# Two layers on 8 cores: paced weight loads, rounding on GpSimd, scan products grouped by shape

### Which function is being tuned?

```python
# layer 0: gated delta rule (16 heads, keys 64, values 128)
x = hidden * rsqrt(mean(hidden**2) + EPS) * norm_w
q = silu(causal_conv4(x @ q_w.T)); k = silu(causal_conv4(x @ k_w.T)); v = silu(causal_conv4(x @ v_w.T))
beta = sigmoid(x @ b_w.T); g = -exp(A_log) * softplus(x @ a_w.T + dt_bias)
k = normalised(k - mean(k)); q = normalised(q) * 64**-0.5
for t in range(T):
    S = S * exp(g_t); v_new = (v_t - k_t @ S) * beta_t
    S = S + outer(k_t, v_new); o_t = q_t @ S
o = rmsnorm(o) * o_norm_w * silu(x @ g_w.T)
x = layernorm(hidden + o @ o_proj_w.T @ out_proj_w.T)
x = layernorm(x + quant4(x @ Hadamard) @ ternary(weight).T)
# layer 1: attention over a band of 257, then a ternary-weight FFN
x = layernorm(x + local_attention(x @ Wq + bq, x @ Wk + bk, x @ Wv + bv))
wq = clip(round(w * scale), -1, 1) / scale            # w_gate, w_up, w_down: 1024 x 4096 each
x = layernorm(x + (silu(aq(x) @ wq_gate) * (aq(x) @ wq_up)) @ wq_down)
```

### What was edited?

There are three independent parts. (1) The q, k, v and gate weights, which were loaded by one DMA each (q by two), come in pieces: q in four, and k, v and the gate in 20 pieces of 2048 columns, each issued when TensorE has finished one more channel tile; the loads of the 4-bit layer's weight are threaded into the same loop. (2) The scaling and rounding of a piece of FFN weight moves from VectorE to GpSimd, which then also issues its store and the next load. (3) In the scan, the four ramp products of the decays come ahead of the decay products, and the sixteen products of q with the state (64 rows) ahead of the sixteen with the correction (128 rows).

```diff
 def pa_pool(G):
-        G.wait_ge(*ldx[1](1))
-        G.dma_start(out=qkvw_t["q"][:, 0:1024], in_=d_qw[:, 0:1024]).then_inc(*wpa["q0"].done())
-        G.wait_ge(*ldx[8 % 3](8))
-        G.dma_start(out=qkvw_t["q"][:, 1024:8192], in_=d_qw[:, 1024:8192]).then_inc(*wpa["q"].done())
-        G.wait_ge(*ldx[(NT - 1) % 3](NT - 1))
-        for n, d in (("k", d_kw), ("v", d_vw)):
-            G.dma_start(out=qkvw_t[n], in_=d[:, :]).then_inc(*wpa[n].done())
-        G.dma_start(out=gw_t, in_=d_gw[:, :]).then_inc(*w_gate.done())
-        G.wait_ge(*stg.end())
-        for n in range(16):
...
+        G.wait_ge(*ldx[0](0))
+        piece("q", d_qw, 0, 1024, "q0")
+        G.wait_ge(*ldx[13 % 3](13))
+        piece("q", d_qw, 1024, 1024, "q1")
+        G.wait_ge(*ldx[15 % 3](15))
+        piece("q", d_qw, 2048, 2048)
+        piece("q", d_qw, 4096, 4096)
+        paced = [("k", d_kw, o) for o in range(0, 8192, 2048)] + [("v", d_vw, o) for o in range(0, 16384, 2048)] + [
+            ("g", d_gw, o) for o in range(0, 16384, 2048)]
+        n = 0
+        for jj in range(1, 24):
+            G.wait_ge(*PE["pa"]("pj", jj, 1))
+            if jj <= len(paced):
+                piece(*paced[jj - 1], 2048)
+            if jj == 3:
+                G.wait_ge(*stg.end())
+            while n < 16 and jj >= (n + 2 if n < 11 else n + 5):
...
 def decays(a):
             for i in range(4):
                 bank_free(T_, "E", a, i)
                 T_.matmul(bank("E", a, i), idb, ramp.unsqueeze(1).broadcast_to([128, 4, 128]), start=True, stop=False)
+            for i in range(4):
                 for q in range(4):
...
 def ps_tensor(T_):
                 for i in range(4):
-                    T_.wait_ge(*ac("out", "U", r, i))
                     bank_free(T_, "O", r, i)
...
-                        p, hh = (4 * i + q) % 8, 4 * i + q
+                        p = (4 * i + q) % 8
                         T_.matmul(bank("O", r, i)[:, hs(q, 128)], qg_t[r % 2][ps_, hs(p, 128)],
-                                  s_t[r % 2][ps_, hs(p, 128)], start=True, stop=False)
+                                  s_t[r % 2][ps_, hs(p, 128)], start=q == 0, stop=False)
+                for i in range(4):
+                    T_.wait_ge(*ac("out", "U", r, i))
+                    for q in range(4):
+                        hh = 4 * i + q
                         mm = T_.matmul(bank("O", r, i)[:, hs(q, 128)], bt_t[:, hs(hh, 128)], u_t[:, hs(hh, 128)],
-                                       start=False, stop=True)
+                                       start=False, stop=q == 3)
                     mm.then_inc(*pe.done("O", r, i))
 def mb_pool(G):
-        for i in range(len(W_TERN)):
-            G.wait_ge(*ac("w8", i))
-            G.dma_start(out=W_DST[W_TERN[i][0]][:, wcols(i)], in_=w8_t[i % 2]).then_inc(*stw8[i % 2].done(i))
-            if i + 3 < len(W_TERN):
-                load(i + 3)
+        G.wait_ge(*VE["mb"]("winv"))
+        for i in range(len(W_TERN) + 1):
+            if i < len(W_TERN):
+                w = W_TERN[i][0]
+                G.wait_ge(*ldwr[i % 3](i))
+                G.tensor_scalar(wr_t[i % 3], wr_t[i % 3], thr_t[:, w:w + 1], M23, OP.mult,
+                                OP.add).then_inc(*POOL.done("wy", i))
+            if i:
+                G.wait_ge(*ac("w8", i - 1))
+                G.dma_start(out=W_DST[W_TERN[i - 1][0]][:, wcols(i - 1)],
+                            in_=w8_t[(i - 1) % 2]).then_inc(*stw8[(i - 1) % 2].done(i - 1))
+                if i + 2 < len(W_TERN):
+                    load(i + 2)
 def mb_act(S):
-                S.wait_ge(*ve("wy", i))
+                S.wait_ge(*POOL("wy", i))
 def mb_vector(V):
-        def rounds(s, n):
...
-            rounds(s, 0)
...
-            rounds(s, 1)
-            rounds(s, 2)
```

More of the change, by code:

```diff
@@ L268, in program @@
     stq = [sig(f"qkv_stored{i}", 16) for i in range(3)]
-    wpa = {n: sig(f"w_{n}_loaded", 16) for n in ("q0", "q", "k", "v", "ab")}
+    wpa = {n: sig(f"w_{n}_loaded", 16) for n in ("q0", "q1", "q", "k", "v", "ab")}
     signs = sig("sign_rows")
@@ L338, in pa_pool, with piece @@
-        G.dma_start(out=gw_t, in_=d_gw[:, :]).then_inc(*w_gate.done())
-        G.wait_ge(*stg.end())
-        for n in range(16):
[L341 to L348, removed]
+        def piece(n, d, o, w, key=None):
+            G.dma_start(out=(gw_t if n == "g" else qkvw_t[n])[:, o:o + w],
+                        in_=d[:, o:o + w]).then_inc(*(w_gate if n == "g" else wpa[key or n]).done())
@@ new lines, in pa_pool @@
+        G.wait_ge(*ldx[0](0))
[15 more added lines that the diff above has]
+            while n < 16 and jj >= (n + 2 if n < 11 else n + 5):
+                i = n % 8
+                if n >= 11:
+                    G.wait_ge(*ac("fq", i - 3))
+                elif n >= 3:
+                    G.wait_ge(*ac("fa", n - 3))
+                if jj < 3:
+                    break
+                G.dma_start(out=xt_t[n % 3], in_=d_ffw[:, i * 1024:(i + 1) * 1024]).then_inc(*ldf[n % 3].done(n))
+                if n >= 11:
+                    G.dma_start(out=s_fq[(i - 3) * 128:(i - 2) * 128, :], in_=xs_t0[(i - 3) % 2]).then_inc(*st_fq[(i - 3) % 2].done(i - 3))
+                n += 1
+            if jj == 17:
+                G.memset(ga_t, 1.0).then_inc(*signs.done())
+                G.memset(gb_t, -1.0).then_inc(*signs.done())
@@ L351, in pa_pool @@
             G.dma_start(out=s_fq[i * 128:(i + 1) * 128, :], in_=xs_t0[i % 2]).then_inc(*st_fq[i % 2].done(i))
-        G.wait_ge(*PE["pa"]("pj", 15, 1))
-        G.memset(ga_t, 1.0).then_inc(*signs.done())
-        G.memset(gb_t, -1.0).then_inc(*signs.done())
         G.wait_ge(*ve("finv"))
@@ L399, in pa_tensor @@
         project(0, 3)
-        T_.wait_ge(*wpa["q"].end())
+        T_.wait_ge(*wpa["q1"].end())
         T_.wait_ge(*xnf_done(NT - 2))
@@ L418, in pa_tensor @@
         for jj in range(2, 32):
-            if jj in (8, 16):
+            if jj in (2, 8, 16):
                 T_.wait_ge(*wpa[chan(jj)[0]].end())
@@ L828, in ps_pool @@
                                 OP.mult).then_inc(*po.done("kd", l))
+            if l == NT - 1:
+                po.mark("scan_end")
             for dst, src, cs in casts[l:l + 1] if 0 <= l else ():
@@ L1331, in scan_over @@
         stage_over(E, "ps")
-        E.wait_ge(*POOL.end())
+        E.wait_ge(*POOL("scan_end"))
         for b in (0, 1):
@@ L1672, in mb_vector @@
         V.tensor_tensor(c3[:, :, 1], uc_t[:, 8:16], c3[:, :, 0], OP.subtract).then_inc(*ve.done())
-        rounds(0, 0)
-        rounds(0, 1)
-        rounds(0, 2)
         for s in range(1, NT + 3):
```

### Where does the old version spend its time?

One profiled execution on the slowest core, in us unless ns is written; L12 is line 12 of the kernel. 1 busy time (PEld: TensorE's weight loads), 2 busy tenths in 40 slices (PEclk: granted clock), 3 DMA queues, 4 the chain that ended last, 5 costly groups with the idle time before them and its releaser, 6 DMA issues.

```text
span 2684.9 us, 57040 instructions; the slowest of 8 cores (2659.1 to 2684.9 us)
## 1 busy us (share of the span) xinstructions
PE 2166.0 (81%) x21828; PEld 1255.8 (47%) x21828; DVE 1508.1 (56%) x2045; ACT 1293.4 (48%) x1791; POOL 340.5 (13%) x340
## 2 busy tenths in 40 slices
PE   3778968888888888655777877783699999999997
PEld 2333446555656555533445545552344444444443
DVE  3679966555555555424566666651455555555553
ACT  4478877667766667432433333320233333333331
POOL 0000123213213113101211111110000000000000
PEclk7889987877777777667888889996799999999999
DMA  7953533453553564769666667656111212212111
GB/s 193 171 197 126 99 113 115 140 159 101 150 149 111 132 167 118 164 192 246 215 203 191 210 203 218 209 156 192 51 40 40 79 40 56 62 40 79 32 40 40
DMA packets 278358, 351.70 MB, mean 131 GB/s; under 512 B 205648, under 2 KB 207056, under 8 KB 270544
## 3 DMA queue, kind: packets, MB, share of 16 engines
q1 hardware_dynamic: 241120, 168.66, 23.1%
q0 software_dynamic: 30064, 129.06, 17.8%
q10 hardware_dynamic: 6912, 50.33, 6.0%
HBM read 264.89 MB, written 86.32 MB: 131 GB/s over the span
## 4 chain that ended last, share of the span: by engine, by line
PE 41%; DVE 23%; issue 13%; DMA 11%; ACT 10%; POOL 2%; SPq 1%; DVEq 1%; ACTq 0%; POOLq 0%
PE banks L1935 8%; PE banks L1922 8%; DVE cv_sb L532 5%; PE banks L885 4%; PE banks L862 3%; PE banks L1464 3%; DMA s_q<-post_sb 2%; PE banks L984 2%; PE banks L982 2%; DMA wr_sb<-wu 2%; POOL es_sb L813 1%; DMA wr_sb<-wd 1%; DMA xt_sb<-xtok 1%; DMA wr_sb<-wg 1%; PE banks L874 1%
## 5 line engine op out<-in xcount | busy, mean ns | idle before, releaser
L1922 PE MATMUL banks<-tg_sb,xqT_sb 128*128 128x512 fp8e4 x1024 | 243.2, 381 | 26.2 <-ACT g_sb L2001 26.2
L532 DVE SCALAR_TENSOR_TENSOR cv_sb<-pre_sb,convs_sb,cv_sb 128x2048 f32<-128x2048 f32 x96 | 225.7, 2351 | 44.8 <-ACT cv_sb L446 35.0
L1922 PE MATMUL banks<-tu_sb,xqT_sb 128*128 128x512 fp8e4 x1024 | 242.0, 380 | 0.0
L1935 PE MATMUL banks<-td_sb,hT_sb 128*128 128x512 fp8e4 x1024 | 228.1, 382 | 7.3 <-DMA hT_sb<-h_sb 7.3
L2096 DVE SCALAR_TENSOR_TENSOR h_sb<-banks,xs_sb,g_sb 128x512 bf16<-128x512 f32 x128 | 94.5, 748 | 190.7 <-ACT g_sb L2001 134.1
L2001 ACT ACTIVATE g_sb<-banks,xs_sb 128x512 bf16<-128x512 f32 x128 | 84.6, 685 | 181.3 <-PE banks L1922 141.9
L1563 ACT ACTIVATE w_sb<-wr_sb 128x1024 fp8e4<-128x1024 f32 x96 | 98.1, 1052 | 151.7 <-DVE wr_sb L1636 92.7
L1922 PEld LDWEIGHTS banks<-tg_sb,xqT_sb 128*128 128x128 bf16 x1024 | 97.2, 98 | 146.5 <-issue 37.0
L1935 PEld LDWEIGHTS banks<-td_sb,hT_sb 128*128 128x128 bf16 x1024 | 100.0, 98 | 126.7 <-issue 10.6
L1922 PEld LDWEIGHTS banks<-tu_sb,xqT_sb 128*128 128x128 bf16 x1024 | 100.2, 98 | 120.9 <-issue 0.2
L885 PE MATMUL banks<-gw_sb,xnb_sb 128*128 128x512 bf16 x512 | 142.6, 430 | 12.0 <-DVE vb_sb L1205 10.3
(11 more groups left out here) (289 smaller groups left out, 4372.1 us busy)
## 6 DMA issues: line engine op xcount, KB each, us to landing
wf_sb<-wg ACTq DMA_DIRECT2D x16, 1024.0 KB, 5.4
wf_sb<-wu ACTq DMA_DIRECT2D x16, 1024.0 KB, 5.5
wf_sb<-wd ACTq DMA_DIRECT2D x16, 1024.0 KB, 7.6
wr_sb<-wg POOLq DMA_DIRECT2D x32, 512.0 KB, 5.9
wr_sb<-wu POOLq DMA_DIRECT2D x32, 512.0 KB, 5.2
wr_sb<-wd POOLq DMA_DIRECT2D x32, 512.0 KB, 5.5
xt_sb<-xtok SPq DMA_DIRECT2D x16, 512.0 KB, 5.6
xt_sb<-ffw POOLq DMA_DIRECT2D x16, 512.0 KB, 4.3
```

The costliest lines, as they stand in the source:

```text
L532: V.scalar_tensor_tensor(cv, pre[:, i:i + T], convs_t[:, jj * 4 + i:jj * 4 + i + 1], cv, OP.mult, OP.add).then_inc(*ve.done("cv", jj))
L1922: mm = T_.matmul(pb[bank], xqT_t[c % 2][:, k * 128:(k + 1) * 128], t[:, o:o + 512], start=(k == 0), stop=(k == NCH - 1))
L1935: mm = T_.matmul(pb[4 + half], hT_t[:, k * 128:(k + 1) * 128], td_t[:, o:o + 512], start=(k == 0), stop=(k == 31))
```

### How long did it take before?

| what | us |
|---|---|
| measured, median of 3 | 2685.15 (2680.3 to 2687.25) |
| the profiled execution's own time / span of its slowest core | 2686.51 / 2684.9 |
| busy: TensorE, VectorE, ScalarE, GpSimd | 2166.0, 1508.1, 1293.4, 340.5 |
| median from issue to landing of `xt_sb<-xtok`, 512 KB | 5.6 |
| the same of `wr_sb<-wg`, 512 KB | 5.9 |
| TensorE's granted clock, 200 to 630, 700 to 1240, 1320 to 1780 us | 0.85, 0.74, 0.91 of full speed |

### What was predicted before the run?

Three limits hold TensorE: VectorE's taps in the first stage, TensorE's own chain in the scan, VectorE's roundings and load waits in the weight stage; 2685 - 33 - 48 - 20 = 2584 us, 8 in 10 between 2545 and 2630.

### Faster or slower?

New time over old: 0.9611, so faster.

The changed kernel takes 2582.3 us (median of 4 runs, 2576.88 to 2633.39) against 2686.07 us before: a ratio of 0.9611, with a 95% interval of 0.958 to 0.9642. In some runs, here the one of 2633.39 us, the cores of one die are slower; medians count all runs, but ratios, and the differences in us given with them, leave such runs out. The profiled execution took 2586.9 us, its slowest core 2585.2 us.

What follows compares the result with a forecast made beforehand.

Steps and rivals of the forecast that it cites:

- Paced weight loads: forecast 33 us: First stage, until about 360 us: small paced pieces, one 1 MB load per 7.4 us of taps, save 33 us.
- 10 and 23 had been counted: First stage: 10 us from the activation load stretched to 17.80 us, 23 from the q store stretched to 46.56 us.
- Scan products by shape: forecast 48 us: Scan, about 360 to 1180 us: grouping saves 4.4 us a step, 3 of them counted in 16 steps, 48 us.
- the decay products save another half microsecond: Scan: grouping the decay products saves half a microsecond, on top of the output products' gain, within the 4.4 us.
- a part comes back in waits for copies: Scan: TensorE loses part of its saving to waits for copies, so 3 of the 4.4 us count.
- the 3.9 that were counted: Scan: grouped output products need about 2.2 us where the step read took 6.15 us.
- the waits for the correction's copies that were to fall away: Scan: once grouped, half of the 32 output products no longer wait for the correction's copies.
- Rounding on GpSimd: forecast 20 us: Weight and mixing stage, about 1180 to 1800 us: VectorE loses 96 roundings and their load waits; 1.3 us per step, 20 us.
- the 2.3 us worked out from an operation with two inputs: Weight stage: one GpSimd rounding takes about 2.3 us, from GpSimd's 4648 ns for twice the elements.
- I let ScalarE's wait take most of the gain back: Weight stage: the loop of load, rounding, sign, next load grows some 1.6 us, ScalarE still waiting in order.
- The slower way that the prediction named: Weight stage: GpSimd roundings of 5 us or more add 6 us a step, scan gain lost, 2705 us; chance of slower 0.03.

### Why the total was right and two of its three terms were not

**The total.** Forecast were 2584 us, measured 2582.3. This is better than the reasoning deserved: of three terms one held, one was 20 us too large and one 29 us too small, and these two nearly cancelled. The parts measured alone add up to 116 us, where all together gave 104 us; their intervals are wide enough for both.

**Paced weight loads: forecast 33 us, measured 39.5.** The mechanism held. The step was that large weight loads delay one activation load and then the stores of the projected tiles, and that pieces of 1 MB leave room. With this part alone the kernel took 0.9853 of the time before (0.9824 to 0.9883, which has the 33 us inside); in the traces the taps, VectorE's three products per tile, end 33.8 us earlier, 7.0 us of it from the activation loads and 26.8 from the stores, where 10 and 23 had been counted. VectorE's wait for ScalarE in the taps fell from 35.0 to 8.0 us.

**Scan products by shape: forecast 48 us, measured 27.7.** The step that failed was "the decay products save another half microsecond". The reading of the output products was right in kind: 32 products that alternate between 64 and 128 rows take 6.15 us in the step that was read, sorted they take 2.40 us, and with their grouping alone the kernel was 49.8 us faster (ratio 0.9815, 0.9786 to 0.9845). The Trainium skill, in "TensorEngine Tiling (Array Packing)", Key Properties, says that changing the tiling mode drains TensorE; the trace agrees, with a product every 0.16 us or more while shapes alternated and 0.05 to 0.06 us where sixteen of one shape ran.

The decay grouping, by contrast, cost 20.7 us alone (ratio 1.0077, 1.0052 to 1.0103). It saves TensorE about 0.6 us a step, as was forecast, but no bank (a part of PSUM, which ScalarE reads when its products are complete) is complete until all four ramps are done, so ScalarE's exponentials start 1.1 us later and end 0.8 us later. TensorE then waits longer for ScalarE's and VectorE's copies ahead of the second level of the matrix inversion, 32.6 us in 14 steps against 20.1. The gate products after that wait run at the lower clock more often: 0 of 56 blocks were slow there before and 29 of 56 with the decays grouped. Over the scan and the eight cores this is 14.8 us more of waiting and 13.2 us more of gate products against 9.9 us saved. The traces show only that order, wait first and lower clock behind it; the wait was not tried by itself as the cause of the clock. Between the first complete bank and the exponentials there stands, with and without the change, a table load of 1.28 us on ScalarE. The Trainium skill, in "ScalarE: Activation LUTs", What ACT_TABLE_LOAD costs, gives about 1283 ns for it, and the trace agrees.

I had also said that "a part comes back in waits for copies". With that, the output products alone came near the 48 us by luck, since two errors met. The step that was read was a slow one: in the mean the output products save 3.0 us a step and not the 3.9 that were counted, and of the waits for the correction's copies that were to fall away there had been only one, of 4.4 us. And waits for copies took nothing back with the output products grouped alone; what grew was idle time of TensorE with no releaser in the profile, from 28 to 51 us a core, in a scan that was still 46 us shorter. There is no slack at this place: with the sixteen products with the state made three times over, the kernel was 27.9 us slower.

**Rounding on GpSimd: forecast 20 us, measured 49.2** (ratio 0.9817, 0.9791 to 0.9843). The mechanism was right, that VectorE's waits for weight loads matter more than its work; its size was not. With 96 operations put back on VectorE, 96.6 us of work but no wait for a load, the kernel was only 6.4 us slower than the changed one. Two terms were mis-sized. A rounding on GpSimd took 1301 ns and not the 2.3 us worked out from an operation with two inputs; and I let ScalarE's wait take most of the gain back. It did not: ahead of the signs that it takes of the rounded pieces ScalarE idled 162.7 us in all where it had idled 151.7 (less for rounded pieces, 70.2 against 92.7, more for the stores), 11 us more, while the 128.0 us in VectorE's queue, ahead of both layer norms of the step, went entirely. The step shrank from 35.9 to 32.9 us.

**The main cause of the measured 104 us** is thus three delays taken out of the engines' queues: VectorE no longer stands behind weight loads (49 us alone), TensorE no longer changes shape at every output product (50 us alone), the tile stores no longer stand behind bulk weight loads (40 us alone); less 21 us that the decay grouping gives back. Measured one by one these add up to 118 us; the difference to 104 us is within their intervals. The slower way that the prediction named, a GpSimd rounding of 5 us or more, did not arise.

### What carries over to other kernels?

Sort TensorE's products by shape where they all wait for the same thing, but keep the first result early wherever another engine starts on it: a bank finished 1 us later cost more here than the fewer changes of shape saved. An operation that waits for a DMA can be better placed in the queue of an engine that has little else to do, here even at 1.7 times its duration. Before a reading of one step is multiplied by the number of steps, look at several of them. When a forecast lands, measure its terms alone before trusting them.

### What did the runs show of the hardware?

VectorE operations with two SBUF inputs, and some with one, slowed beside the working GpSimd: the gate product of 128x2048 bf16 from 2292 to 2662 ns, the output's gating from 1225 to 1709 ns, and a normalisation of 128x1024 from 827 to 1271 ns, while the add that reads PSUM stayed at 1214 and 1221 ns. With the rounding moved alone the gate product took 2571 ns, with the loads paced alone 2292 ns, so it is the rounding on GpSimd that slows it. The Trainium skill, in "GPSIMD Engine Reference", Specifications, says that GpSimd shares its SBUF interfaces with VectorE; these rows agree. VectorE had time for it here: it still waited 109.8 us for TensorE's product. What sets the granted clock was not tried by itself: the runs show only that more gate blocks are slow behind the longer wait, where the granted clock of one core was 0.55 to 0.85 in 12 of 14 steps and had been 1.00 in all 14.
